# Gathers in one unrolled stream, with one column of rows in 128 fetched through SyncE

## The chip, the cores and the metric

The kernel runs on one core of one Trainium2 chip. Times are device microseconds of one execution. Before the change three runs took 10880.54, 10877.46 and 10876.42 us, median 10877.46.

## The reference

64 graphs of 128 nodes, each node a token of 128 floats, all float32. Eight residual layers follow one another, each on the layer norm of x: a graph network (a 17 tap convolution, messages, a gated recurrent unit), a mixture of 8 experts, a gated graph attention, a mixture of 6 experts, a masked attention, a **product-key memory**, a graph convolution and a mixture of 8 experts. The sixth layer is the one that matters here:

```python
kv_scores, indices = _pk(x, Wq_pk, pk_keys)            # 16 best of 16384 pairs, per token and head (8 heads)
ind = indices + offsets[None, None, :, None]
k = jnp.einsum('bnhk,bnhkd->bnhd', kv_scores, keys_table[ind])
v = jnp.einsum('bnhk,bnhkd->bnhd', kv_scores, values_table[ind])
sim = jnp.einsum('bihd,bjhd->bhij', q, k)              # then a causal softmax, attn @ v, and Wo
```

Every token needs 8 x 16 = 128 rows of a table in HBM (a row is key and value side by side, 256 floats, 1 KB), weighted and summed per head. For 64 x 128 tokens these are 1,048,576 rows, 1.07 GB.

## The kernel before

A tile is one graph: 128 tokens on 128 partitions. A group is four tiles, so there are 16 groups. For a tile, `idx_cur` holds 128 columns of row numbers, one number per token and column, and `wgt_cur` the weights.

**Gathering.** `gather_pool` (line 1128) lets GpSimd (POOL) issue one indirect DMA per column: 128 rows, one per partition, into the next of RING = 24 slots of `ring`. `sum_dve` (lines 1145, 1147, 1153) lets VectorE (DVE) multiply each landed column by its weight and add it up; the sixteenth of a head goes to `kv`. `sums_done` counts the columns summed, and POOL waits for it before it uses a slot again. There are 512 columns in a group and 8192 in all.

**Passes.** Work is software pipelined over three groups. In pass i the group "cur" goes through the first five layers and the search for its keys, the group "mid" has its columns gathered and summed and its attention turns, the group "old" has its last tile's attention ("last") and the last two layers. `one_pass` writes the order of a pass's stages out by hand, the same on every engine:

```python
parts = [(tail, "last"), (front, "l0gnn"), (front, "l0ffn"), (gather and not front, "late"),
         (front, "l1gnn"), (gather, 0), (front, "l1ffn"), (front, "l2gnn"),
         (tail, "l3gnn"), (gather, 1), (front, "search"), (gather, 2), (tail, "l3route"), (front, "early"),
         (tail and not front, "l3experts"), (True, "keep")]
```

The lookups (`lookup_dve`, line 1069 writes `idx_cur`) turn what the search found into row numbers: tiles 0 and 1 of a group at the end of its pass as cur ("early"), tiles 2 and 3 during the next pass, inside `l0ffn` and `l1ffn`. There are 18 passes: 0 without a gather, 1, a hardware loop `Fori` over 2 to 15, 16 without cur, 17 with old alone. Each pass is a block of its own: it ends with a barrier of all engines that sets all semaphores to zero. Ahead of it POOL waits until all 512 columns are summed, DVE copies x from cur to mid and from mid to old (lines 1480 and 1482), and ScalarE (ACT) copies four more buffers. SyncE (SP) loads x and the adjacency of the next group at the top of a pass (lines 1389, 1390) and stores the finished group at its end (line 1395).

**DVE's order.** Between its other instructions DVE calls `fill(n)`: n x PACE (0.8) more columns are due, and it sums them, waiting for each to land. An attention turn of tile t first sums all of t's columns.

Of the kernel before, what the change touches and what calls it, by code (L numbers as in the profile page):

```python
# [12 lines left out]
P = 128  # L28
B = 64
GRAPHS = 4  # L30
T = GRAPHS * P
GROUPS = B // GRAPHS
# [7 lines left out]
RING = 24  # L40
PER_TILE = HEADS * TOPK
NEG = 9.0e15
LOW = -3.0e38
PACE = 0.8
# [39 lines left out]
class Steps:  # L84


    def __init__(self, sem, names):
        self.sem = sem
        self.value = {n: k + 1 for k, n in enumerate(names)}
        self.count = len(names)  # L90

    def at(self, name, turn=0):

        return self.value[name] + turn * self.count


def build(nc, x_d, adj_d, table_d, wbig_d, cols_d, rows_d, b2_d, out_d):
# [3 lines left out]
    with ExitStack() as ctx:  # L101
# [40 lines left out]
        x_cur = sb("x_cur", [P, T])  # L142
        x_mid = sb("x_mid", [P, T])
        x_old = sb("x_old", [P, T])
        adj_row = sb("adj_row", [P, T])
        adjT = sb("adjT", [P, T])
        adjT_mid = sb("adjT_mid", [P, T])
        adjT_old = sb("adjT_old", [P, T])
        xn = sb("xn", [P, T])
        xnT = sb("xnT", [P, T])  # L150
        xnT_mid = sb("xnT_mid", [P, T])
# [5 lines left out]
        bn_st = sb("bn_st", [P, GRAPHS, 6])  # L157
        bn_mv = sb("bn_mv", [P, GRAPHS, 2])
        std = sb("std", [P, GRAPHS])
        rstd = sb("rstd", [P, GRAPHS])  # L160
        tmps = sb("tmps", [P, 7 * T])
        tmp = [tmps[:, k * T:(k + 1) * T] for k in range(7)]
        h1pad = sb("h1pad", [P, GRAPHS, P + 2 * PAD])

        sml = [sb(f"sml{k}", [P, GRAPHS, 8]) for k in range(5)]
        idx8 = sb("idx8", [P, GRAPHS, 8], U32)
        col4 = [sb(f"col4{k}", [P, GRAPHS]) for k in range(4)]
        expert_wT = sb("expert_wT", [8, T])

        coord, coord_sq, sq_row, coord_m2 = tmp[5][0:3, :], tmp[4][0:3, :], tmp[6][0:1, :], expert_wT[0:3, :]  # L170
# [8 lines left out]
        cand = tmp[4][:, 0:HEADS * CAND].rearrange("p (h c) -> p h c", h=HEADS)  # L179
        fscore, pos, posf, fidx = (tmp[6][:, k * PER_TILE:(k + 1) * PER_TILE].rearrange("p (h k) -> p h k", h=HEADS)  # L180
# [14 lines left out]
        xq_last = sb("xq_last", [P, P])  # L195

        ps = [ctx.enter_context(nc.psum_tensor(f"ps{k}", [P, 512], F32))[:] for k in range(8)]

        code = ps[5][:, 0:HEADS * CAND].rearrange("p (h c) -> p h c", h=HEADS)
# [4 lines left out]
        x_in = sem("x_in")  # L204
# [5 lines left out]
        sums_done = sem("sums_done")  # L210

        def steps(stage, pe, act, dve):
            return tuple(Steps(sem(f"{stage}_{e}"), n) for e, n in (("pe", pe), ("act", act), ("dve", dve)))

        LN_P, LN_A, LN_D = ["xnT"], ["std", "xnT"], ["var", "xn"]
        G0 = steps("l0gnn", ["adjT", *LN_P, "h1", "s", "sq", "conv", "dist", "msg", "nmp", "gh", "r", "z", "gi", "o"],
                   ["adjT", *LN_A, "h1", "s", "s2", "sq", "xconv", "exp", "msg", "nmp", "r", "z", "n"],
                   [*LN_D, "conv", "A", "pre_n", "o", "x"])

# [50 lines left out]
        def x_of(e, experts):  # L270
# [3 lines left out]
        F0 = moe_steps("l0ffn", ["gate"], [], [], 8, 2, 2)  # L274
        F1 = moe_steps("l1ffn", ["rh", "gate"], ["rh", "exp", "exp2"], ["max", "gap"], 6, 1, 3)
        F3 = moe_steps("l3ffn", ["gate", "xn2T"], ["exp", "std2", "xn2T"], ["max", "var2", "xn2"], 8, 4, 2)
        G1 = steps("l1gnn", [*LN_P, "hT", "h", "hA", "e", "hp"], [*LN_A, "hT", "h", "hA", "exp", "hp", "coeff"],
                   [*LN_D, "e", "att", "logit", "x"])
        G2 = steps("l2gnn", [*LN_P, "v", "q", "k", "s", "pT", "oT", "y"], [*LN_A, "v", "q", "k", "exp", "pT", "oT"],
                   [*LN_D, "s", "p", "x"])  # L280
        blk = range(8)
        PK = steps("search", [*LN_P, *[n for b in blk for n in (("q", b), ("sim", b, 0), ("sim", b, 1))]],
                   [*LN_A, *[n for b in blk for n in (("q", b), ("sim", b))]],
                   [*LN_D, *[("top", b) for b in blk], "num"])

        EARLY = steps("early", [], ["w"], [(n, g) for g in (0, 1) for n in ("gap", "idx")])
        LATE = steps("late", [], [("w", 2), ("w", 3)], [(n, g) for g in (2, 3) for n in ("gap", "idx")])
        AT = steps("attend", ["q0", "q1", "k0", "k1", "s0", "s1", "pT0", "pT1", "o0", "o1", "y"],
                   ["q0", "q1", "k0", "k1", "e0", "e1", "pT0", "pT1", "o0", "o1"],
                   ["s0", "s1", "p0", "p1", "x"])  # L290
        G3 = steps("l3gnn", [*LN_P, "agg", "h0", "h1", "y"], [*LN_A, "h0", "h1"], [*LN_D, "h", "x"])

        def v4(ap):
            return ap.rearrange("p (g d) -> p g d", g=GRAPHS)
# [16 lines left out]


        def ln_dve(dve, ch, S, x, out, fill):
            Pe, A, D = S
            for g in range(GRAPHS):
                ins = nc.vector.bn_stats(bn_st[:, g, :], tok(x, g))  # L316
            ch.link(ins)
            for g in range(GRAPHS):
                ins = nc.vector.bn_aggr(bn_mv[:, g, :], bn_st[:, g, :])  # L319
            ins.then_inc(D.sem, 1)  # L320
            fill(4)
            dve.wait_ge(A.sem, A.at("std"))
            ch.link(nc.vector.reciprocal(rstd, std))
            for g in range(GRAPHS):
                ins = nc.vector.tensor_scalar(tok(out, g), tok(x, g), bn_mv[:, g, 0:1], rstd[:, g:g + 1],  # L325
                                              ALU.subtract, ALU.mult)
            ins.then_inc(D.sem, 1)
            dve.wait_ge(D.sem, D.at("xn"))

        def ln_act(act, S, var="var"):  # L330
            Pe, A, D = S
            act.wait_ge(D.sem, D.at(var))
            nc.scalar.activation(std, bn_mv[:, :, 1], ACT.Sqrt, bias=eps_col[:, 0:1]).then_inc(A.sem, 1)

        def xnT_act(act, S, to=xnT):
            Pe, A, D = S
            act.wait_ge(Pe.sem, Pe.at("xnT"))
            nc.scalar.copy(to, ps[0]).then_inc(A.sem, 1)  # L338

        def ln_pe(pe, S):  # L340
            Pe, A, D = S
            pe.wait_ge(D.sem, D.at("xn"))
            for g in range(GRAPHS):
                ins = nc.tensor.transpose(tok(ps[0], g), tok(xn, g), ident)  # L344
            ins.then_inc(Pe.sem, 1)
# [4 lines left out]
        def bias_row(out, row, n):  # L350

            return mm(out, ones[0:1, :], row.unsqueeze(1).to_broadcast([1, GRAPHS, n]), True, False)

        def chunk(ap, k, n=P):
            return ap[:, k * n:(k + 1) * n]

# [222 lines left out]
        def l0ffn_act(act, ch, late):  # L579
# [4 lines left out]
            if late:  # L584
                weights_act(act, LATE, 2)
# [970 lines left out]
```

## Time and profile before

| | |
|---|---|
| median of three runs | 10877.46 us |
| the profiled execution's own time | 10846.49 us |
| its span, first to last instruction | 10844.6 us |
| granted TensorE clock, mean | 0.666 of 2.4 GHz |
| first gather issued, last gather issued | 342.55 us, 10729.45 us |

The profile's page gives each engine's busy time and the costliest groups of instructions. A group's line ends with the idle time of its engine just before its instructions and with what ended most of that idle time ("issue" where the profile shows nothing that was waited for). Times in the timeline count from the span's start.

### The profile page before, as it was taken

The numbers are of one execution on the slowest core, as the hardware profiler recorded it, in microseconds if no ns is written. First come the engines' busy times: TensorE is split into PE (matmuls) and PEld (weight loads), VectorE is DVE, ScalarE is ACT, GpSimd is POOL, SyncE is SP. The second block draws the span as 40 slices with busy tenths as digits, with TensorE's granted clock in tenths as the row PEclk, the third lists the DMA queues.
The fourth block names the chain that finished last, engine by engine and source line by source line (L and its number), as shares of the span: only waits on it lengthen the run. The fifth ranks groups of instructions, "written<-read, shape, count | busy, mean of one in ns | idle before, by whom it ended". The sixth has DMA issues, their size and how long they took to land. (4 is left out here: it accounts for less than half of the span.)

```text
span 10844.6 us, 94826 instructions
## 1 busy us (share of the span) xinstructions
PE 4965.3 (46%) x21440; PEld 3367.2 (31%) x21440; DVE 7695.2 (71%) x28283; ACT 2359.0 (22%) x4413; POOL 7780.2 (72%) x8205
## 2 busy tenths in 40 slices
PE   6432545354454535545364454535445364454205
PEld 3221333232333323323243333323333233333104
DVE  4775786777778676786777768676786777778644
ACT  2211222122222212222122222212222122222102
POOL 0577777777777777777777777777777777777774
PEclk7655667576666767667676666667667676666557
DMA  1233333333333333333333333333333333333332
GB/s 48 79 105 105 105 106 104 105 105 105 105 105 105 105 105 106 105 106 104 105 105 105 105 105 105 105 105 105 105 106 104 105 106 105 105 105 105 104 105 63
DMA packets 419804, 1106.17 MB, mean 102 GB/s; under 512 B 131897, under 2 KB 156609, under 8 KB 418754
## 3 DMA queue, kind: packets, MB, share of 16 engines
q0 software_dynamic: 393216, 1074.27, 34.5%
q1 hardware_dynamic: 25922, 24.91, 0.7%
q14 instruction: 478, 3.92, 0.1%
q8 instruction: 188, 3.08, 0.1%
HBM read 1094.46 MB, written 4.19 MB: 101 GB/s over the span
## 5 line engine op out<-in xcount | busy, mean ns | idle before, releaser
L1128 POOL DMA_INDIRECT ring<-in_table_dram,idx_cur x8192 | 7778.2, 949 | 2949.4 <-issue 2461.8
L1147 DVE SCALAR_TENSOR_TENSOR ps<-ring,wgt_cur,ps 128x256 f32<-128x256 f32 x7168 | 3252.9, 484 | 2115.5 <-DMA ring<-in_table_dram,idx_cur 2073.1
L348 PE MATMUL ps<-wbig,tmps 128*128 128x128 f32 (+1 forms) x8832 | 1267.3, 326 | 962.5 <-ACT tmps L968 748.2
L348 PEld LDWEIGHTS ps<-wbig,tmps 128*128 128x128 f32 (+1 forms) x8832 | 1206.6, 236 | 1561.0 <-ACT tmps L968 930.2
L348 PE MATMUL ps<-xnT,wbig 128*128 128x512 f32 (+2 forms) x1248 | 926.1, 841 | 55.6 <-ACT xnT L338 43.2
L344 PE MATMUL ps<-ident,xn 128*128 128x128 f32 x512 | 141.9, 432 | 1224.2 <-DVE xn L325 1224.2
L528 ACT ACTIVATE tmps<-ps,cols 128x512 f32<-128x512 f32 x608 | 417.8, 687 | 1064.5 <-PE ps L348 1064.5
L348 PE MATMUL ps<-xnT_mid,wbig 128*128 128x128 f32 x768 | 177.5, 425 | 854.1 <-DVE place L1012 577.6
L344 PEld LDWEIGHTS ps<-ident,xn 128*128 128x128 f32 x512 | 91.1, 216 | 1255.6 <-DVE xn L325 1251.4
L348 PEld LDWEIGHTS ps<-xnT_mid,wbig 128*128 128x128 f32 x768 | 165.8, 328 | 865.6 <-issue 853.5
L1145 DVE TENSOR_SCALAR ps<-ring,wgt_cur 128x256 f32<-128x256 f32 x512 | 238.5, 482 | 263.6 <-DMA ring<-in_table_dram,idx_cur 261.7
L1153 DVE SCALAR_TENSOR_TENSOR kv<-ring,wgt_cur,ps 128x256 f32<-128x256 f32 x512 | 240.0, 477 | 217.7 <-DMA ring<-in_table_dram,idx_cur 215.6
L973 ACT COPY simb<-ps 128x512 f32<-128x512 f32 x256 | 137.4, 589 | 1149.4 <-DVE place L1012 1086.6
L348 PE MATMUL ps<-xq_last,wbig 128*128 128x128 f32 x256 | 59.1, 424 | 684.8 <-issue 457.4
L348 PE MATMUL ps<-at_k,wbig 128*128 128x512 f32 x512 | 292.2, 655 | 111.7 <-DVE at_k L550 111.6
L348 PE MATMUL ps<-at_q,wbig 128*128 128x512 f32 x512 | 309.5, 697 | 61.8 <-DVE at_q L550 61.8
L1208 ACT ACTIVATE at_q<-ps 128x512 f32<-128x512 f32 x64 | 38.2, 597 | 1362.9 <-PE ps L348 1362.9
L348 PE MATMUL ps<-tmps 128*128 128x128 f32 x1280 | 226.6, 336 | 226.1 <-DVE tmps L840 172.1
L1063 DVE TENSOR_TENSOR simb<-ps,tmps 128x1600 f32<-128x1600 f32 (+1 forms) x192 | 327.5, 1706 | 2.3
L1066 DVE TENSOR_REDUCE tmps<-simb 128x32 f32<-128x1600 f32 (+1 forms) x192 | 326.6, 1701 | 0.2
L348 PEld LDWEIGHTS ps<-xnT,wbig 128*128 128x128 f32 (+2 forms) x1248 | 254.7, 248 | 227.0 <-issue 108.0
L348 PE MATMUL ps<-tmps,wbig 128*128 128x512 f32 x480 | 299.4, 735 | 14.6 <-DVE tmps L1283 14.6
(253 smaller groups left out, 9313.2 us busy)
## 6 DMA issues: line engine op xcount, KB each, us to landing
ring<-in_table_dram,idx_cur POOLq DMA_INDIRECT x8192, 2.7
wbig<-in_wbig_dram SPq DMA_DIRECT2D x1, 10027.0 KB, 29.1
x_cur<-in_x_dram SPq DMA_DIRECT2D x16, 256.0 KB, 3.8
adj_row<-in_adj_dram SPq DMA_DIRECT2D x16, 256.0 KB, 4.4
out_dram<-x_old SPq DMA_DIRECT2D x16, 256.0 KB, 3.0
wbig<-in_wbig_dram SPq DMA_DIRECT2D x1, 1793.5 KB
cols<-in_cols_dram SPq DMA_DIRECT2D x1, 202.5 KB
rows<-in_rows_dram SPq DMA_DIRECT2D x1, 2.6 KB
```

Source lines behind the costliest of these rows:

```text
L344: ins = nc.tensor.transpose(tok(ps[0], g), tok(xn, g), ident)
L348: return nc.tensor.matmul(out, lhsT, rhs, start=start, stop=stop, skip_group_check=True)
L528: nc.scalar.activation(hidden[n % 3], ps[n % 2], ACT.Gelu, bias=C(bias, n)).then_inc(A.sem, 1)
L973: ins = nc.scalar.copy(simb[:, b % 2, 4 * hh:4 * hh + 4, :], v4(ps[2 + hh]))
L1063: ch.link(nc.vector.tensor_tensor(look, code[:, hs, 0:n].unsqueeze(2).to_broadcast(shape), posf[:, hs, ks].unsqueeze(3).to_broadcast(shape ...
L1066: ch.link(nc.vector.tensor_reduce(fidx[:, hs, ks], look, AXX, ALU.min, apply_absolute_value=True))
L1128: pool.indirect_dma_start(ring[:, n % RING, :], None, table_d, bass.IndirectOffsetOnAxis(idx_cur[:, c:c + 1], 0))\
L1145: nc.vector.tensor_scalar(acc, ring[:, n % RING, :], w, None, ALU.mult).then_inc(sums_done, 1)
L1147: nc.vector.scalar_tensor_tensor(acc, ring[:, n % RING, :], w, acc, ALU.mult, ALU.add)\
L1153: nc.vector.scalar_tensor_tensor(out, ring[:, n % RING, :], w, acc, ALU.mult, ALU.add)\
L1208: nc.scalar.mul(at_buf[f][0], ps[at_bank[f][0]], float(P) ** -0.5).then_inc(A.sem, 1)
```

## The change

- **One stream.** All 18 passes are unrolled in one block, and the barriers between them, the clearing of semaphores, the wait for all 512 sums and the copies are gone. Each semaphore counts through the whole kernel. x, the transposed adjacency and the queries go round in 3, 3 and 2 buffers. The order of the stages stays; "last" now stands behind `l0gnn` instead of ahead of it.
- **POOL** goes from tile to tile, and waits at each for that tile's row numbers. It gathers columns 0 to 126 of each tile: 64 x 127 = 8128 gathers.
- **SP** fetches column 127: for each of a tile's 128 tokens it reads the row number from SBUF into a register and issues one transfer of 1 KB to that token's partition: 8192 of them. For that it waits for the tile's row numbers and until the tile two before is summed.
- **Sizes.** The ring has 22 slots, PACE is 0.84, and at "early" the columns due are held to 100 short of the end of mid's last tile.
- **Loads and stores** stand in SP's one order: x and adjacency of a pass, the row fetches of mid's four tiles, a wait for old's last expert, its store, a wait for that store, and then the next pass. The adjacency waits for the last use of its buffer, a pass earlier.

```diff
-RING = 24
+RING = 22
+BY_SYNC = 1
+BY_POOL = PER_TILE - BY_SYNC
-PACE = 0.8
+PACE = 0.84
+BEFORE_EARLY = 100
...
         def gather_pool(pool):
-            for n in range(GRAPHS * PER_TILE):
-                t, k, h, half = row_of(n)
-                if n % PER_TILE == 0 and t >= 2:
-                    pool.wait_ge(LATE[2].sem, LATE[2].at(("idx", t)))
-                if n >= RING:
-                    pool.wait_ge(sums_done, n - RING + 1)
...
-            pool.wait_ge(sums_done, GRAPHS * PER_TILE)
-            pool.dma_reset(range(ring_full[0].num, ring_full[-1].num + 1))
+            for t in range(B):
+                pool.wait_ge(lookup[t][2].sem, lookup[t][2].at("idx"))
+                for r in range(BY_POOL):
+                    g, (_, k, h, half) = t * BY_POOL + r, row_of(r)
+                    if g >= RING:
+                        before = g - RING
+                        pool.wait_ge(sums_done, before // BY_POOL * PER_TILE + before % BY_POOL + 1)
+                    c = h * TOPK + k
+                    pool.indirect_dma_start(ring[:, g % RING, :], None, table_d,
+                                            bass.IndirectOffsetOnAxis(lookup_slot(idx_cur, t)[:, c:c + 1], 0))\
+                        .then_inc(ring_full[g % RING], 16)
+
+        def rows_sync(sp, t):
+
+            sp.wait_ge(lookup[t][2].sem, lookup[t][2].at("idx"))
+            if t >= 2:
+                sp.wait_ge(sums_done, (t - 1) * PER_TILE)
+            for p in range(P):
+                for j in range(BY_SYNC):
+                    _, k, h, half = row_of(BY_POOL + j)
+                    c = h * TOPK + k
+                    row = sp.value_load(lookup_slot(idx_cur, t)[p:p + 1, c:c + 1], min_val=0,
+                                        max_val=HEADS * NUM_KV - 1)
+                    sp.dma_start(sync_rows[p:p + 1, t % 2, j, :], table_d[bass.ds(row, 1), :])\
+                        .then_inc(rows_full[t % 4], 16)
...
+            if r < BY_POOL:
+                g = t * BY_POOL + r
+                row = ring[:, g % RING, :]
+                dve.wait_ge(ring_full[g % RING], 16 * (g // RING + 1))
+            else:
+                row = sync_rows[:, t % 2, r - BY_POOL, :]
+                dve.wait_ge(rows_full[t % 4], 16 * P * BY_SYNC * (t // 4 + 1))
...
-        one_pass(0, True, False, False)
-        one_pass(1, True, True, False)
-        with nc.Fori(2, GROUPS) as i:
-            one_pass(i, True, True, True)
-        one_pass(GROUPS, False, True, True)
-        one_pass(GROUPS + 1, False, False, True)
...
+            def _(sp):
+                for p in range(PASSES):
+                    if p < len(groups):
+                        gr = groups[p]
+                        here = slice(gr.first, gr.first + gr.size)
+                        sp.dma_start(v4(x_of_group(gr)), x_d[here].rearrange("g n d -> n g d"))\
+                            .then_inc(x_in[p % 3], 16)
+                        if p >= 1:
+                            last, name = END_OF[p - 1]["adj"]
+                            sp.wait_ge(last.sem, last.at(name))
+                        sp.dma_start(v4(adj_row_buf[:, 0:gr.size * P]), adj_d[here].rearrange("g n m -> n g m"))\
+                            .then_inc(adj_in, 16)
+                    if p == 0:
+                        sp.dma_start(wbig[:, w_first:], wbig_d[:, w_first:]).then_inc(weights_in, 16)
+                    if 1 <= p <= len(groups):
+                        for t in groups[p - 1].tiles:
+                            rows_sync(sp, t)
+                    if p >= 2:
+                        gr = groups[p - 2]
+                        here = slice(gr.first, gr.first + gr.size)
+                        last, name = END_OF[p - 2]["l3experts"]
+                        sp.wait_ge(last.sem, last.at(name))
+                        sp.dma_start(out_d[here].rearrange("g n d -> n g d"), v4(x_of_group(gr))).then_inc(x_out, 16)
+                        sp.wait_ge(x_out, 16 * (p - 1))
...
+                def bound():
+
+                    return min(looked[0] * PER_TILE, (attended[0] + 2) * PER_TILE)
...
+                def fill(n):
+
+                    due[0] = max(min(due[0] + n * PACE, bound()), done[0])
+                    sums(int(due[0]))
...
+                    elif kind == "early":
+                        due[0] = max(min(due[0], what.first * PER_TILE - BEFORE_EARLY), done[0])
```

## Rows read from the trace of the kernel before

**Rows 1.** The page's part 1: busy time, share of the span, instructions of each engine.
```profile
PE 4965.3 (46%) x21440; PEld 3367.2 (31%) x21440; DVE 7695.2 (71%) x28283; ACT 2359.0 (22%) x4413; POOL 7780.2 (72%) x8205
```
**Rows 2.** The page's part 5: count, busy us, mean ns, idle before, releaser.
```profile
L1128 POOL DMA_INDIRECT ring<-in_table_dram,idx_cur x8192 | 7778.2, 949 | 2949.4 <-issue 2461.8
L1147 DVE SCALAR_TENSOR_TENSOR ps<-ring,wgt_cur,ps 128x256 f32<-128x256 f32 x7168 | 3252.9, 484 | 2115.5 <-DMA ring<-in_table_dram,idx_cur 2073.1
```
**Rows 3.** Who waited for whom: us in total, times, longest us.
```profile
POOL ring L1128 <- DVE ps L1147: 426.1, 1399, 0.3
...
DVE ps L1147 <- DMA ring<-in_table_dram,idx_cur: 2073.1, 2823, 2.9
DVE ps L1145 <- DMA ring<-in_table_dram,idx_cur: 261.7, 218, 8.6
DVE kv L1153 <- DMA ring<-in_table_dram,idx_cur: 215.6, 288, 1.6
```
**Rows 4.** Timeline of POOL: start us, duration us, what, idle before it.
```profile
342.55 1.10 POOL L1128 DMA_INDIRECT ring<-in_table_dram,idx_cur  x1 [339.81 <-issue]
...
982.80 0.95 POOL L1128 DMA_INDIRECT ring<-in_table_dram,idx_cur  x1 [0.30 <-issue]
988.61 0.95 POOL L1128 DMA_INDIRECT ring<-in_table_dram,idx_cur  x1 [4.86 <-issue]
...
1629.53 0.95 POOL L1128 DMA_INDIRECT ring<-in_table_dram,idx_cur  x1 [0.30 <-issue]
1638.88 0.94 POOL L1128 DMA_INDIRECT ring<-in_table_dram,idx_cur  x1 [8.40 <-issue]
...
10729.45 0.95 POOL L1128 DMA_INDIRECT ring<-in_table_dram,idx_cur  x1 [0.30 <-issue]
```
**Rows 5.** Busy by stretch (a pass in the loop): PE, PEld, DVE, ACT, POOL, clock, DMA.
```profile
1638.90:2289.40 650.50, 307.10 (x1342) 207.80 (x1341) 479.15 (x1767) 147.97 (x276) 486.19 (x512) 0.68 0.37 105
```
**Rows 6.** Timeline around the end of pass 0: row numbers, copy, wait for x.
```profile
318.46 0.29 DVE L1069 TENSOR_TENSOR idx_cur<-tmps,head_base 128x128 uint32<-128x128 f32 x1
...
338.90 0.29 DVE L1069 TENSOR_TENSOR idx_cur<-tmps,head_base 128x128 uint32<-128x128 f32 x1
...
340.30 0.43 DVE L1482 COPY x_mid<-x_cur 128x512 f32<-128x512 f32 x1
...
344.80 0.87 DVE L316 BATCH_NORM_STATS2 bn_st<-x_cur 128x6 f32<-128x128 f32 x4 [4.07 <-DMA x_cur<-in_x_dram]
```
**Rows 7.** Timeline behind the last gather.
```profile
10732.19 0.48 DVE L1153 SCALAR_TENSOR_TENSOR kv<-ring,wgt_cur,ps 128x256 f32<-128x256 f32 x1 [0.73 <-DMA ring<-in_table_dram,idx_cur]
...
10734.30 3.40 PE L348 MATMUL ps<-xq_last,wbig 128*128 128x128 f32 x16 [55.52 <-PEq L1483]
...
10737.53 1.04 PE L1178 MATMUL ps<-ident,kv 128*128 128x128 f32 x8
```
**Rows 8.** Lines 1389, 1395, 1217, 1128: duration ns or landing us, min/median/max.
```profile
L1389 SPq DMA_DIRECT2D x_cur<-in_x_dram x16: 368/373/400, 11.9 to 9438.0; - x16
L1389 SPq FUSED_REGOPS  x14: 43/43/51, 988.0 to 9437.8; - x14
L1389 SPq MOVE x_cur<-in_x_dram x14: 29/29/35, 988.1 to 9437.9; - x14
DMA to landing us min/median/max: 2.8/3.8/4.1
...
DMA to landing us min/median/max: 2.3/3.0/3.1
...
L1217 ACT ACTIVATION_READ_ACCUMULATOR at_s<-at_s,at_max x256: 185/187/188, 517.3 to 10743.0; 128x1 f32 x128
L1217 ACT ACT_TABLE_LOAD  x46: 1283/1283/1283, 511.8 to 10739.3; - x46
...
DMA to landing us min/median/max: 2.6/2.7/4.9
```
**Rows 9.** What the DMA queue of SP waited for: us in total, times, longest us.
```profile
SPq L1395 <- DVE x_old L539: 9413.5, 16, 623.8
```

More of the change, by code:

```diff
@@ L84, with __init__, at @@
 class Steps:
-    def __init__(self, sem, names):
+    def __init__(self, sem, names, base):
         self.sem = sem
[L89 to L94, printed above, removed]
+        self.value = {n: base + k + 1 for k, n in enumerate(names)}
+    def at(self, name):
+        return self.value[name]
+class Group:
+    def __init__(self, number, first, size):
+        self.number, self.first, self.size = number, first, size
+        self.tiles = range(first, first + size)
 def build(nc, x_d, adj_d, table_d, wbig_d, cols_d, rows_d, b2_d, out_d):
@@ L272, in x_of, with x_of_group, adjT_of_group, xq_of_group @@
             return ("x", e) if e < experts - 1 else "x"
[L274 to L291, printed above, removed]
+        lookup = [steps("lookup", [], ["w"], ["gap", "idx"]) for _ in range(B)]
+        attend = [steps("attend", ["q0", "q1", "k0", "k1", "s0", "s1", "pT0", "pT1", "o0", "o1", "y"],
+                        ["q0", "q1", "k0", "k1", "e0", "e1", "pT0", "pT1", "o0", "o1"],
+                        ["s0", "s1", "p0", "p1", "x"]) for _ in range(B)]
+        groups = [Group(n, sum(SIZES[:n]), size) for n, size in enumerate(SIZES)]
+        def x_of_group(gr):
+            return x_bufs[gr.number % 3][:, 0:gr.size * P]
+        def adjT_of_group(gr):
+            return adjT_bufs[gr.number % 3][:, 0:gr.size * P]
+        def xq_of_group(gr):
+            return xq_bufs[gr.number % 2][:, 0:gr.size * P]
         def v4(ap):
-            return ap.rearrange("p (g d) -> p g d", g=GRAPHS)
+            return ap.rearrange("p (g d) -> p g d", d=P)
         def tok(ap, g):
@@ L330, in ln_act @@
[L330 to L345, printed above, removed]
@@ L1485, in build, with pass_of, turn @@
[L1485 to L1490 removed]
+        ENGINES = [stages_of(gr) for gr in groups]
+        PE_OF, ACT_OF, DVE_OF, END_OF = ([e[k] for e in ENGINES] for k in range(4))
+        PASSES = len(groups) + 2
+        def pass_of(p):
+            cur = groups[p] if p < len(groups) else None
+            mid = groups[p - 1] if 1 <= p <= len(groups) else None
+            old = groups[p - 2] if p >= 2 else None
+            turns = [("attend", t) for t in mid.tiles[:-1]] if mid else []
+            late = list(mid.tiles[2:]) if mid else []
+            def turn(k):
+                return turns[k:k + 1]
+            out = []
+            out += [("l0gnn", cur)] if cur else []
+            out += [("attend", old.tiles[-1])] if old else []
+            out += [("l0ffn", cur, late[0] if late else None)] if cur else [("late", t) for t in late]
+            out += [("l1gnn", cur)] if cur else []
+            out += [("l1ffn", cur, late[1] if late[1:] else None)] if cur else []
+            out += turn(0)
+            out += [("l2gnn", cur)] if cur else []
+            out += [("l3gnn", old)] if old else []
+            out += turn(1)
+            out += [("search", cur)] if cur else []
+            out += turn(2)
+            out += [("l3route", old)] if old else []
+            out += [("early", cur, old)] if cur else [("l3experts", old)]
+            return out
@@ new lines, in build, with end_of @@
+        order = [step for p in range(PASSES) for step in pass_of(p)]
+        def end_of(step):
+            kind, what = step[:2]
+            if kind == "attend":
+                return [(attend[what][2], "x")]
+            if kind == "late":
+                return [(lookup[what][2], "idx")]
+            if kind == "early":
+                out = [(lookup[what.tiles[:2][-1]][2], "idx")]
+                return out + ([END_OF[step[2].number]["l3experts"]] if step[2] else [])
+            if kind == "l3route":
+                return []
+            return [END_OF[what.number][kind]]
```

1730 lines of the change are left out of this document (869 added, 861 removed).

## The prediction

> **What bounds the kernel now.** I read the page first. DVE is busy 71% of the span and POOL 72%, TensorE 46%, ACT 22% [rows 1]; no engine is full by its own share, so the question is which one never pauses while the others wait for it. The costliest groups answer it. POOL's 8192 gathers take 949 ns each and DVE's sums 484 ns, and DVE's idle time ahead of its sums is ended almost wholly by a landed gather [rows 2]. The waits say it the other way round: DVE waited 2073 + 262 + 216 = 2550 us for gathers, while POOL's longest wait for a sum was 0.3 us [rows 3], which is also the ordinary pause between two gathers [rows 4]. So POOL is never held by the ring. DVE keeps up with it, and everything else hangs on DVE.
>
> POOL's timeline then gives the whole span in four pieces [rows 4]. The first gather starts at 342.55, the last at 10729.45. Between them lie 8191 intervals. Fifteen are boundaries between passes: two of them stand in the rows, 982.80 to 988.61 (5.81 us) and 1629.53 to 1638.88 (9.35); the first and the last boundary are of the short kind and thirteen of the long, 133.4 us together. The other 8176 take 10386.9 - 133.4 = 10253.5 us, 1.2541 us each. So the span is 342.6 of start, 10253.5 of gathering, 133.4 of boundaries and 115.1 behind the last gather's issue: 10844.6. The profiled execution took 10846.5, 1.9 more than its span; the median of the runs, 10877.5, is 31 us (0.29%) above that. I make the sum in the span and carry the difference to the median.
>
> **The change part by part.**
>
> *One gather in 128 leaves POOL.* 64 x 1.2541 = -80.3 us, as long as POOL stays the bound. I leave 1.2541 as it is. Pass 1 is unrolled code already and ran at (982.80 - 342.55) / 511 = 1.2529 us, pass 2, the loop's first, at (1629.53 - 988.61) / 511 = 1.2542 [rows 4]; unrolling is worth at most 0.0012 x 8127 = 10 us, and I keep that for the range.
>
> *The boundaries go.* Today POOL stops at a boundary until the last column is summed, the copies are made and the barrier is through. In one stream it only needs the row numbers of the next tile. Those of tile 0 are written 24 us ahead of the end of pass 0 and those of tile 1 four us ahead of it [rows 6], and the same stage stands at the end of every pass; with 100 columns still due at its start, POOL comes to a new group's first tile after that. Tiles 2 and 3 have their lookups in l0ffn and l1ffn, and POOL reaches them two and three times 127 x 1.2541 = 159 us after it began the first. Fifteen boundaries become ordinary intervals: -(133.4 - 15 x 1.2541) = -114.6.
>
> *The start.* POOL need no longer wait for pass 0 to end. Tile 0's row numbers are written at 318.46 + 0.29 = 318.75 [rows 6], so it starts near 318.9 instead of 342.55: -23.65. It can run 22 columns ahead, 27.6 us, to 346.5. DVE's first sums stand some 2 us behind 340.3, where pass 0 ends in DVE's rows, so the ring does not fill.
>
> *The tail.* Today the last sum ends at 10732.67, then come the barrier, the queries of the last attention turn at 10734.30 and the key transposes, the first to need the sums, at 10737.53 [rows 7]. The queries no longer stand behind a barrier: 4.7 us less. Column 126 and column 127 are now both summed behind the last landing, 0.5 more [rows 2]: -4.2.
>
> *Removed and covered: nothing.* The copies (0.43 us each on DVE) and the clearing lie on engines with room: in a pass of the loop DVE is busy 479 of 650 us [rows 5]. That room of 170 us is the cover; without it every DVE microsecond would count.
>
> *The ring of 22, PACE, the cap.* A ring of 24 never held POOL for more than the 0.3 us of its ordinary pause [rows 3]. 22 slots let DVE stay away for 27.6 us; its longest wait in the rows is 8.6 us for a gather, and for x at a pass's start 4.07 [rows 3, 6]. Counting the calls, a full pass hands out 616 units of fill: 493 columns at 0.8 and 517 at 0.84, against the 512 that a pass needs. So sums are asked for slightly faster than POOL brings them, and DVE goes on waiting for landings. Nothing.
>
> *Waits added.* On POOL one per tile for the row numbers, done long before; all gathers stand behind it. On SP the store of old waits for its last expert, then for its own landing (3.0 us), and only then x of the next pass is issued (0.37) and lands 3.8 us later [rows 8]. Behind that wait stands DVE's whole next pass. 7.2 us, less the few DVE still needs to end "early", is some 4 us of DVE, as today [rows 6]; today it follows the barrier, now POOL goes on under it, covered by the 27.6 us of ring. DVE's wait for column 127 is the third, and it hangs on SP's pace.
>
> *SP's 8192 row fetches.* SP is idle now: 9413 us of waiting for the last expert [rows 9]. A transfer addressed by a register is in the trace: 373 ns for the DMA, 43 for the address, 29 for a move, 445 together [rows 8]. The read of a number from SBUF into a register is not. Below, it costs nothing: 0.445 us a token. Above, it costs the fastest landing of a DMA of this queue that the rows show, 2.3: 2.75 a token. What it is nearest to is an engine's small read inside the core, ACT's read of its accumulator, 187 ns [rows 8]; with that and some gaps I take 0.75 us. A tile needs 128 x 0.75 = 96 us of SP against POOL's 159, so it is hidden, and SP's order lets the fourth tile's rows end before the store is due. POOL stays the bound while 8192 c < 8128 x 1.2541, that is for c under 1.244 us.
>
> **The sum.** -80.3 - 114.6 - 23.65 - 4.2 = -222.7 us: 318.9 + 8127 x 1.2541 + 110.9 = 10621.9 in the span, 10623.8 as a profiled execution, and 10877.5 - 222.7 = **10655 us** against the median. Its own bounds: pace 1.2529 to 1.256 (-10, +15), start and tail 5 each, the 31 us between profile and median: 10630 to 10690.
>
> **Rivals.**
>
> *A: as summed, 10655.* For it: POOL's even timeline and its unused ring.
>
> *B: the boundaries come back as another wait, 10655 + 115 = 10770.* If DVE, with x late at a pass's start and an attention turn forced early, stays away for more than the ring's 27.6 us, POOL stops 8 us or so at each boundary again. For it: x does come later than DVE, 4.07 us [rows 6]. Against: that is a seventh of the cover. Still faster.
>
> *C: SP becomes the bound, and the kernel is slower.* One mechanism: each of 8192 tokens costs SP c, one after another, with no second read begun before the first transfer is issued, and DVE cannot sum column 127 until the tile's 128th row has landed. From c = 1.244 SP sets the pace; from 318.9 + 8192 c + 111 = 10844.6 + 22, c = 1.274, the kernel is slower by over 0.2%. Were the read like the rows' nearest load of another kind, ACT's table load of 1.283 us [rows 8], c is 1.73 and the span 14600, some 14630 against the median. For it: the bounds of c hold both sides of 1.244, and the queue shows transfers of 0.4 us with nothing to overlap them. Against: a number of 4 bytes inside the core is far nearer to 0.19 us than to a table. The Trainium skill speaks for C: "Runtime: NRT & Kernel Launch", section "The launch sequence", gives some 1.3 us to a load of registers from HBM. By an estimate from it c would be 1.75 and the span about 14,770; "DMA: Bandwidth & Descriptors", section "Latency and other measured facts", gives a tensor load a floor of some 600 ns, by which c would be about 1.05 and the sum stay. No row of this trace shows such a load, and the numbers here lie in SBUF.
>
> **How the numbers follow.** A 0.80, B 0.09, C 0.11. A and B are faster by more than 0.2% (22 us, about what a measurement of this kernel can tell from no change): 0.89. The narrow band of C between 1.244 and 1.274, where SP eats the gain, holds the time within 0.2% or just under it: 0.02. The rest of C is slower: 0.09. The range goes from A's lower end to B: 10630 to 10775, which leaves out C and little else.
>
> **What would show it.** POOL's first gather near 319, about 8128 gathers at 1.251 to 1.256 us with no interval of 5 us or more between passes, and some 111 us behind the last. POOL's waits for sums at 0.3 us; DVE's idle time still ended by landings of `ring`, not of `sync_rows`. On SP, issues of row fetches 0.6 to 1.2 us apart, with SP idle between tiles. Wrong would be: SP issuing without a pause and DVE waiting for `sync_rows` (C); POOL idle by microseconds on DVE's sums or on x at each pass's start (B); gathers longer than 949 ns beside SP's transfers, which I put at nothing and which every 10 ns would raise by 81 us.

## The result, and the profile after

The changed kernel takes 10982.19 us (median of 8 runs, 10912.03 to 10988.51); the kernel before took 10876.87 beside it (8 runs). The ratio is 1.0075, 95% interval 1.0049 to 1.0101: slower, by some 82 us in the mean. The times of the changed kernel lie at two levels, three of eight near 10914 and five near 10985; the profiled execution is of the upper one (10986.51, span 10984.6).

The page of the kernel after, busy time, the chain that ended last, and the groups that answer to [rows 2]:

```profile
PE 4948.7 (45%) x21440; PEld 3352.5 (31%) x21440; DVE 7514.8 (68%) x28299; ACT 2329.8 (21%) x4364; POOL 7768.8 (71%) x8141
...
SPq 65%; issue 17%; PE 1%; DMA 0%; DVE 0%; ACT 0%; POOL 0%; DVEq 0%
SPq L1206 44%; SPq L1208 21%; PE ps L309 1%; DMA out_dram<-x 0%; DMA sync_rows<-in_table_dram 0%; DVE tmps L382 0%; DVE x L661 0%; SPq L1451 0%; DMA ring<-in_table_dram,idx_cur 0%; SPq L1446 0%; DVE xn L456 0%; DVE ps L1230 0%; PE ps L1258 0%; POOL ring L1193 0%; PE ps L475 0%
...
L1193 POOL DMA_INDIRECT ring<-in_table_dram,idx_cur x8128 | 7766.8, 956 | 3079.8 <-issue 1797.0
L1230 DVE SCALAR_TENSOR_TENSOR ps<-ring,wgt_cur,ps 128x256 f32<-128x256 f32 x7168 | 3093.7, 483 | 920.2 <-DMA ring<-in_table_dram,idx_cur 879.3
...
L1235 DVE SCALAR_TENSOR_TENSOR kv<-sync_rows,wgt_cur,ps 128x256 f32<-128x256 f32 x64 | 30.6, 478 | 985.5 <-DMA sync_rows<-in_table_dram 973.1
```

No engine is busy for a larger share than before [rows 1], and the chain, which follows back what each last thing had waited for, is SP's queue: 65% in two of its lines and 17% in "issue", the pauses between its instructions. Line 1206 reads a row number into a register and checks it, line 1208 issues the transfer. The 64 sums of column 127 have 985.5 us of idle time ahead of them, more than the 7168 sums of gathered columns together.

The waits of the kernel after (us in total, times, longest us), against [rows 3]:

```profile
DVE kv L1235 <- DMA sync_rows<-in_table_dram: 973.1, 46, 29.6
DVE ps L1230 <- DMA ring<-in_table_dram,idx_cur: 879.3, 1215, 2.6
...
POOL ring L1193 <- DVE ps L1230: 704.0, 1930, 54.8
...
DVE bn_st L447 <- DMA x<-in_x_dram: 247.8, 15, 76.3
```

POOL, which never waited more than 0.3 us for a sum before, now waits up to 54.8 us: the ring fills while DVE stands at column 127 (up to 29.6 us) or for an x that comes late (once 76.3 us, which is where the 54.8 belong). And what the queue of SP waited for, against the 9413.5 us of [rows 9]:

```profile
SPq L1451 <- DVE col L1043: 184.9, 1, 184.9
SPq L1206 <- DVE idx_cur L385: 121.2, 1, 121.2
SPq L1462 <- DVE x L661: 111.1, 1, 111.1
SPq L1463 <- DVE x L661: 35.7, 8, 5.1
SPq L1446 <- DMA out_dram<-x: 25.7, 13, 2.5
```

Of the three waits of over 100 us two lie ahead of the first row and one behind the last. In between, the last two rows, SP waited 35.7 + 25.7 us in all. The start and the end, in the timelines of POOL (first and last gather) and of all engines behind it, against [rows 4, 7]:

```profile
320.17 1.14 POOL L1193 DMA_INDIRECT ring<-in_table_dram,idx_cur  x1 [317.43 <-DVE idx_cur L385]
...
10848.41 0.94 POOL L1193 DMA_INDIRECT ring<-in_table_dram,idx_cur  x1 [0.30 <-issue]
...
10865.89 4.04 SPq L1208 DMA_DIRECT2D sync_rows<-in_table_dram  x4
...
10870.90 0.48 DVE L1235 SCALAR_TENSOR_TENSOR kv<-sync_rows,wgt_cur,ps 128x256 f32<-128x256 f32 x1 [19.20 <-DMA sync_rows<-in_table_dram]
10871.43 1.57 PEld L1258 LDWEIGHTS ps<-ident,kv 128*128 128x128 f32 x8 [65.11 <-DVE kv L1235]
```

POOL is through at 10848, SP issues its last row at 10869.7, and the end hangs on that. What SP does is in the view of single lines (duration in ns min/median/max, first and last start in us), lines 1206 and 1208 of the kernel after:

```profile
L1206 SPq TENSOR_LOAD <-idx_cur x8192: 437/508/731, 319.9 to 10868.7; - x200
L1206 SPq FUSED_REGOPS  x8192: 152/152/178, 320.4 to 10869.3; - x200
L1206 SPq SEQ_ASSERT  x8192: 18/18/28, 320.6 to 10869.5; - x200
...
L1208 SPq FUSED_REGOPS  x8192: 42/42/42, 320.7 to 10869.5; - x200
L1208 SPq MOVE sync_rows<-in_table_dram x8192: 29/29/38, 320.8 to 10869.6; - x200
L1208 SPq DMA_DIRECT2D sync_rows<-in_table_dram x8192: 254/255/317, 320.9 to 10869.7; - x200
```

These are six instructions for a token, where the prediction counted four. One token in the chain of that kernel, in order of time (start us, us, what; "issue" is a gap between two instructions):

```profile
5586.81 0.51 SPq L1206
5587.31 0.03 issue
5587.34 0.15 SPq L1206
5587.50 0.05 issue
5587.55 0.02 SPq L1206
5587.56 0.05 issue
5587.61 0.04 SPq L1208
5587.66 0.04 issue
5587.70 0.03 SPq L1208
5587.73 0.03 issue
5587.76 0.26 SPq L1208
5588.02 0.04 issue
```

This token takes 1.25 us: 0.51 for the read, 0.17 for the bounds check (two instructions), 0.33 for address, move and issue, 0.24 of gaps. The time of a token from its read to the next one's, which the prediction calls c, is 1.278 in the mean over all tokens but those at the pass ends. It lies above the 1.244 of the prediction at which POOL stops being the bound, and rival C's formula applies. The span in its pieces: first read at 319.9, 8192 x 1.278 = 10469, some 84 of pauses at the 15 pass ends, 112 behind the last token: 10985.

The pass ends are the piece that the formula did not have. SP's timeline at a late one:

```profile
9540.84 7.00 SPq L1208 DMA_DIRECT2D sync_rows<-in_table_dram  x6
9552.61 0.42 SPq L1463 DMA_DIRECT2D out_dram<-x  x1
9554.94 0.40 SPq L1446 DMA_DIRECT2D x<-in_x_dram  x1
9555.38 0.50 SPq L1451 DMA_DIRECT2D adj_row<-in_adj_dram  x1
9556.88 12.93 SPq L1208 DMA_DIRECT2D sync_rows<-in_table_dram  x11
```

4.8 us of waiting for the last expert, 2.3 until the store has landed, 1.0 for the two loads: some 8 us in which SP does nothing for the rows (the 1.0 up to 9556.88 is the next token's own read and check). The early ones cost 1 to 4 us.

### The profile page after: what moved, and what is told of

It reads as the page before. It is cut to its first block, busy times and chain, and to the rows that moved or that the text cites. A ratio compares the mean times of both kernels' runs of the same rounds, so it can differ in the third digit from the quotient of the medians.

```text
span 10984.6 us, 143277 instructions
## 1 busy us (share of the span) xinstructions
PE 4948.7 (45%) x21440; PEld 3352.5 (31%) x21440; DVE 7514.8 (68%) x28299; ACT 2329.8 (21%) x4364; POOL 7768.8 (71%) x8141
## 4 chain that ended last, share of the span: by engine, by line
SPq 65%; issue 17%; PE 1%; DMA 0%; DVE 0%; ACT 0%; POOL 0%; DVEq 0%
SPq L1206 44%; SPq L1208 21%; PE ps L309 1%; DMA out_dram<-x 0%; DMA sync_rows<-in_table_dram 0%; DVE tmps L382 0%; DVE x L661 0%; SPq L1451 0%; DMA ring<-in_table_dram,idx_cur 0%; SPq L1446 0%; DVE xn L456 0%; DVE ps L1230 0%; PE ps L1258 0%; POOL ring L1193 0%; PE ps L475 0%
## 5 line engine op out<-in xcount | busy, mean ns | idle before, releaser
L1230 DVE SCALAR_TENSOR_TENSOR ps<-ring,wgt_cur,ps 128x256 f32<-128x256 f32 x7168 | 3093.7, 483 | 920.2 <-DMA ring<-in_table_dram,idx_cur 879.3
L309 PE MATMUL ps<-xq,wbig 128*128 128x128 f32 (+1 forms) x1280 | 456.2, 525 | 1188.4 <-DVE place L1122 857.3
L309 PE MATMUL ps<-xnT,wbig 128*128 128x512 f32 (+2 forms) x992 | 685.2, 789 | 44.9 <-ACT xnT L469 32.4
L1235 DVE SCALAR_TENSOR_TENSOR kv<-sync_rows,wgt_cur,ps 128x256 f32<-128x256 f32 x64 | 30.6, 478 | 985.5 <-DMA sync_rows<-in_table_dram 973.1
L309 PEld LDWEIGHTS ps<-xq,wbig 128*128 128x128 f32 x1280 | 261.7, 300 | 1235.2 <-DVE place L1122 861.7
L661 DVE SCALAR_TENSOR_TENSOR x<-ps,sml,x 128x128 f32<-128x128 f32 x1408 | 395.3, 343 | 154.6 <-PE ps L309 143.5
L309 PEld LDWEIGHTS ps<-tmps 128*128 128x128 f32 x1280 | 207.9, 248 | 393.3 <-DVE tmps L962 293.0
L1258 PE MATMUL ps<-ident,kv 128*128 128x128 f32 x512 | 95.2, 349 | 494.4 <-DVE kv L1235 494.4
```

What stands on the lines that cost most here:

```text
L661: ins = nc.vector.scalar_tensor_tensor(tok(x, g), tok(ps[2 + e % 2], g), sml[4][:, g, e:e + 1], tok(x, g), ALU.mult, ALU.add)
L1230: nc.vector.scalar_tensor_tensor(acc, row, w, acc, ALU.mult, ALU.add)\
L1258: ins = nc.tensor.transpose(chunk(banks[at_bank[f][1]], j), kv[:, t % 2, 4 * f + j, 0:P], ident)
```

## The experiments

My theory from here on: SP takes its instructions one after another, and the sum of those of one token is the pace of the whole kernel once it is over 1.244 us. Rivals: the 8192 small transfers hold up POOL's gathers in the DMA queues; the unrolled stream itself costs time; the loads that stand behind the rows in SP's order make the loss. The kernel before took 10853.13 us beside the first four (13 runs), 10876.0 beside e5 and e6, 10851.5 beside e7, 10850.5 beside the last three.

**e1, the bounds check away.** It leaves out the check that a row number lies between 0 and 131071, and nothing else.

```diff
-row = sp.value_load(lookup_slot(idx_cur, t)[p:p + 1, c:c + 1], min_val=0,
-                    max_val=HEADS * NUM_KV - 1)
+row = nc.values_load(lookup_slot(idx_cur, t)[p:p + 1, c:c + 1], [mybir.EngineType.SP],
+                     min_val=0, max_val=HEADS * NUM_KV - 1,
+                     skip_runtime_bounds_check_because="the lookup makes 0 to 131071")
```

> The changed kernel with the number's bounds check left out of every row fetch (one register operation of 152 ns and an assert of 18 ns, with the gaps behind them). Theory (SP's own instructions per token, 1.278 us, set the pace): a token falls to about 1.00 us, 128 tokens take 128 us against POOL's 159, POOL is the bound again and the time is about 319 + 8127 x 1.259 + 111 = 10660 us. Rival 1 (the row transfers wait in the DMA queue, SP is only held up by them): SP's time per token stays near 1.28 and the time near 10980. Rival 2 (the unrolled stream with its loads behind the rows is what costs): above 10850.

Measured: 10647.14 us, ratio 0.9807 (0.9791 to 0.9824). Faster than the kernel before by what the change was forecast to bring. In the groups, the waits and the queue of SP:

```profile
L1193 POOL DMA_INDIRECT ring<-in_table_dram,idx_cur x8128 | 7734.3, 952 | 2792.6 <-issue 1900.4
...
POOL ring L1193 <- DVE ps L1231: 497.8, 1634, 0.3
...
SPq L1464 <- DVE x L661: 1944.8, 15, 159.4
```

c is 0.985 now (reads 0.509 as before), SP waits 1945 us at the pass ends for the last expert, and POOL's longest wait for a sum is 0.3 us again. DVE waits for no row of SP's. All 8192 transfers are still there, so it was not their traffic.

**e2, the stream without SP's rows.** POOL gathers all 128 columns.

```diff
-BY_SYNC = 1
+BY_SYNC = 0
...
-                        for t in groups[p - 1].tiles:
-                            rows_sync(sp, t)
+                        pass
...
```

> One unrolled stream, ring of 22, all else as in the changed kernel, but POOL gathers all 128 columns and SP fetches no rows. Theory: the stream is worth what the prediction gave it without the 64 gathers: 319 + 8191 x 1.2545 + 111 = 10706 us, no wait of POOL over a few us. Rival 2 (the stream, the smaller ring or the in-order loads cost): above 10877.

Measured: 10717.35 us, ratio 0.9877 (0.9861 to 0.9894). First gather at 319.14, last at 10600.00, 8191 intervals of 1.2551 in the mean, 111 behind the last. So the one stream alone is worth 1.2%, and with e1 the column given to SP another 0.7%.

**e3, loads and stores from ACT.** SP keeps the rows and the weights. ACT issues a pass's x and adjacency at its start and the store at its end.

```diff
-                for p in range(PASSES):
...
-                        for t in groups[p - 1].tiles:
-                            rows_sync(sp, t)
...
+                sp.dma_start(wbig[:, w_first:], wbig_d[:, w_first:]).then_inc(weights_in, 16)
+                for t in range(B):
+                    rows_sync(sp, t)
...
+                    act.dma_start(v4(x_of_group(gr)), x_d[here].rearrange("g n d -> n g d")).then_inc(x_in[p % 3], 16)
...
```

> The changed kernel, but the loads of x and of the adjacency and the stores are issued by ACT, so that SP does nothing but row fetches. Theory (SP's time per token sets the pace, the boundaries are only the smaller rest): the pauses of SP at pass ends, some 82 us together, go, 320 + 8192 x 1.2777 + 116 = 10903 us; DVE and TensorE no longer wait for x and the adjacency. Rival 3 (the loads held behind the rows are the main loss): near 10660.

Measured: 10926.15 us (10857.02 to 10931.32, two of ten runs near 10860), ratio 1.0055 (1.0038 to 1.0072). The reads of line 1206 there:

```profile
L1206 SPq TENSOR_LOAD <-idx_cur x8192: 432/493/942, 343.1 to 10811.1; - x200
```

From the first to the last read (10811.1 - 343.1) / 8191 = 1.278 us, with no pauses in it: the pass ends are gone, the pace is not. The start is 23 us later: SP issues the weights at 11.21 us, together with ACT's first x, and DVE begins on that x at 38.64 us, against 14.36 in the changed kernel. The loss at the pass ends is real (84 us less there, 23 given back at the start), but without it the kernel is still slower than before, by 0.55%; only the two runs near 10860 come level with it.

**e4, SP's rows in odd tiles only.** 4096 rows, 8160 gathers.

```diff
+def by_pool(t):
+    return PER_TILE - BY_SYNC * (t % 2)
...
+            if t % 2 == 0:
+                return
...
```

> The changed kernel, but SP fetches column 127 of every second tile only; POOL gathers 128 and 127 columns in turn, 8160 in all. SP's instructions per token are unchanged. Theory: 164 us of SP per two tiles of 319 us are hidden, 319 + 8159 x 1.2575 + 111 = 10690 us. Rival 1 (the transfers cost in proportion to their number): half way between without any and with all of them, about 10840.

Measured: 10677.28 us, ratio 0.9838 (0.9821 to 0.9854). c is unchanged, 1.278, but SP has two tiles' time for one tile's rows and waits for DVE between them (2671.9 us for sums, 2205.1 for the last expert). POOL's longest wait for a sum is 0.3 us. Same check, same unrolling, same pace of SP, no loss: what counts is SP's total against POOL's.

**e5, each number read twice.** Built on e1; it leaves out the bounds check.

```diff
+nc.values_load(lookup_slot(idx_cur, t)[p:p + 1, c:c + 1], [mybir.EngineType.SP],
...
 row = nc.values_load(lookup_slot(idx_cur, t)[p:p + 1, c:c + 1], [mybir.EngineType.SP],
...
```

> The kernel without the bounds check, with each row number read twice (the second read is the one used). My theory: SP takes its instructions one after another, so the read alone has a price, its time from its own start to the next instruction's, 0.54 us, on top of 0.986: c = 1.53 us a token, above the 1.244 at which POOL stops being the bound. SP then sets the pace again: 320 + 8192 x 1.53 + some 80 of pauses at the pass ends + 116 = about 13,050 us, and SP issues without a pause. Rival: reads overlap (what a read costs is its latency, and a second one goes beside the first), or the check's own instructions were what the pace hung on: then c stays below 1.244 and the time stays near 10,650.

Measured: 10659.18 us, one run (10876.0 beside it). The profile shows 8192 reads, not 16384: the first one was unused and is not in the program. The run says nothing on the question and stands as a repeat of e1.

**e6, the changed kernel again.** No edit.

> The changed kernel once more, unedited. Its times so far fall at two levels, near 10,914 and near 10,985 us. If my theory holds for both levels, the difference of some 72 us is 8.8 ns more or less in each of SP's 8192 tokens, and a profile at the lower level would show a mean of some 1.269 us a token in place of 1.278, with SP issuing without a pause either way. If instead the pauses between the tiles or at the pass ends differ, the mean per token is 1.278 again and the pauses are 72 us shorter.

Measured: 10977.04 us (five runs, 10909.37 to 10987.49), ratio 1.0064 (1.0034 to 1.0093). The two levels again, two runs near 10911 and three near 10982; its profile was of the upper one, with c 1.278 as before. What sets the level is open. At either the kernel is slower than the 10876.0 beside it.

**e7, both reads used.** As e5, the address made of both; it leaves out the bounds check.

```diff
+once = nc.values_load(lookup_slot(idx_cur, t)[p:p + 1, c:c + 1], [mybir.EngineType.SP],
...
 row = nc.values_load(lookup_slot(idx_cur, t)[p:p + 1, c:c + 1], [mybir.EngineType.SP],
...
-sp.dma_start(sync_rows[p:p + 1, t % 2, j, :], table_d[bass.ds(row, 1), :])
+sp.dma_start(sync_rows[p:p + 1, t % 2, j, :], table_d[bass.ds((row & once).with_bounds(
+    min_val=0, max_val=HEADS * NUM_KV - 1), 1), :])
```

> The kernel without the bounds check, with each row number read twice and the transfer addressed by the bitwise AND of the two reads, so that both are needed (in the run before, the first read was not in the program: 8192 loads, as with one). My theory: SP takes its instructions one after another. The second read adds 0.547 us from its start to the next instruction's, the AND some 0.08 to 0.09 as the other register operations: c = 0.986 + 0.547 + 0.085 = 1.62 us a token (1.53 if the AND costs nothing), above the 1.244 at which POOL stops being the bound. Time 320 + 8192 x 1.62 + some 80 at the pass ends + 116 = about 13,790 us (13,050 with c at 1.53); SP issues without a pause and DVE waits for sync_rows. Rival: a read's 0.5 us is latency, a second read goes beside the first, and c stays under 1.244: then the time stays near 10,650.

Measured: 11668.24 us, one run. The two reads, by line:

```profile
L1206 SPq TENSOR_LOAD <-idx_cur x8192: 432/510/719, 316.7 to 11554.2; - x200
...
L1209 SPq TENSOR_LOAD <-idx_cur x8192: 266/274/301, 317.2 to 11554.8; - x200
```

SP is the bound again, (11554.2 - 316.7) / 8191 = 1.372 us a token with the pass ends, and the kernel 817 us slower than the one before. So SP's instructions do set the time. But I had the second read at 0.547 and it takes 0.274, and some 0.03 to the next: 1.62 - 0.24 = 1.38. A read has no single price: the one right behind a transfer's issue takes 0.51, the one behind another read half of that.

**e8, four reads, then four transfers.** The changed kernel, its bounds check kept; only SP's order is changed.

```diff
+AT_ONCE = 4
...
-            for p in range(P):
+            for p in range(0, P, AT_ONCE):
...
-                    row = sp.value_load(lookup_slot(idx_cur, t)[p:p + 1, c:c + 1], min_val=0,
-                                        max_val=HEADS * NUM_KV - 1)
-                    sp.dma_start(sync_rows[p:p + 1, t % 2, j, :], table_d[bass.ds(row, 1), :])
...
+                    rows = [sp.value_load(lookup_slot(idx_cur, t)[q:q + 1, c:c + 1], min_val=0,
+                                          max_val=HEADS * NUM_KV - 1) for q in range(p, p + AT_ONCE)]
+                    for q, row in zip(range(p, p + AT_ONCE), rows):
+                        sp.dma_start(sync_rows[q:q + 1, t % 2, j, :], table_d[bass.ds(row, 1), :])
...
```

> The changed kernel with its bounds check, but SP reads and checks the row numbers of four tokens and then issues their four transfers. In the run before, a read right behind a transfer's issue took 0.50 us and a read right behind another read 0.27. Theory 1, the issue ahead makes the read slow: here three reads of four stand behind no issue, so c = (0.546 + 3 x 0.306)/4 + 0.205 + 0.071 + 0.089 + 0.063 + 0.303 = 1.10 us, under 1.244: POOL is the bound again and the time is near e1's, 10,650. Theory 2, a read is fast only with another read directly ahead of it: the check stands between the reads here, c stays near 1.28 and the time near 10,980. Theory 3, an issue that stands behind another issue is slower by what the reads gain: c near 1.28 too, but with reads of 0.27 us in the trace.

Measured: 10637.77 us (two runs), ratio 0.9804 (0.9784 to 0.9823). SP's two lines:

```profile
L1207 SPq TENSOR_LOAD <-idx_cur x8192: 260/273/722, 317.1 to 10430.9; - x200
...
L1210 SPq DMA_DIRECT2D sync_rows<-in_table_dram x8192: 224/225/323, 319.7 to 10432.9; - x200
```

The same 49152 instructions in another order, and c falls from 1.278 to 1.060, below the threshold; POOL is the bound and the kernel is 2% faster than before. Taken apart by what stands ahead: the reads behind an issue take 0.533, those behind a check's last instruction 0.269. So a fast read needs no other read directly ahead of it (theory 2 as put). Theory 3 falls too: an issue behind another issue is shorter, 0.225 against 0.255, which is about half of the difference to the expected 1.10.

Theory 1 gave the right order of c, but that the issue ahead is what makes a read slow isn't shown. In e4, SP often stands still before a tile's first read; this one starts 151 us after the last issue:

```profile
L1218 SPq TENSOR_LOAD <-idx_cur x1: 443/443/443, 4485.8 to 4485.8; - x1
```

The 22 reads of e4 that come more than 10 us after an issue take 0.444 in the median. An issue right ahead is then worth some 0.07 to 0.09 us; the rest of the way down to 0.27 is seen only where another read stands shortly ahead, with at most its check in between.

**e9, one column and a half by SP.** Four reads and then four transfers, two columns in odd tiles, a ring of 20 slots; it leaves out the bounds check.

```diff
-RING = 22
+RING = 20
...
+def by_sync(t):
+    return 1 + t % 2
...
+def by_pool(t):
+    return PER_TILE - by_sync(t)
...
```

> No bounds check, four reads and then four transfers, and SP takes two columns of every odd tile and one of every even one (12288 rows; POOL 8096 gathers; ring of 20). By the reads of 0.50 and 0.27 us c = (0.526 + 3 x 0.306)/4 + 0.079 + 0.063 + 0.297 = 0.80, with the slow tokens some 0.82: 192 x 0.82 = 157 us in two tiles' mean against POOL's 126.5 x 1.256 = 158.9, so POOL just stays the bound: 319 + 8096 x 1.256 + 117 + 2 = about 10,607 us, 40 below the kernel without the check. If c is above 0.82 SP is the bound again: 320 + 12288 c + 80 + 116, 10,840 at 0.84; with c unchanged at 0.986, 12,630.

Measured: 10621.76 us (10621.56 to 10625.06), ratio 0.9789 (0.9772 to 0.9805). c is 0.80; SP just keeps up, and this is the fastest version. It gains 17 us on e10 where 40 were expected. 19 of the rest are one stall:

```profile
918.67 0.94 POOL L1208 DMA_INDIRECT ring<-in_table_dram,idx_cur  x1 [0.30 <-issue]
939.20 0.94 POOL L1208 DMA_INDIRECT ring<-in_table_dram,idx_cur  x1 [19.59 <-DVE ps L1248]
```

It stands where the first group's rows end and the third group's x is loaded, as in the changed kernel: SP works through the first group's 768 rows without a pause, 768 x 0.80 = 614 us from 321 to 935, x stands behind them, and DVE waits for it (38.5 us).

**e10, e1 again**, beside e8 and e9; it leaves out the bounds check.

> The kernel without the bounds check once more, on the same chip as the two before it, to hold them against. Theory: POOL is the bound, 10,650 us as before (10,647 and, with the dead read, 10,659).

Measured: 10638.98 us (10635.24 to 10641.94), ratio 0.9806 (0.9789 to 0.9822), as e1. e9's four times lie all below e10's four.

## Why the prediction was wrong, point by point

**The price of a token failed.** The step is "SP's 8192 row fetches", with c = 0.75. The text put the read at ACT's 187 ns "and some gaps"; what the runs showed in its place, per token:

| | predicted | measured |
|---|---|---|
| issue, address, move | 0.445 | 0.255 + 0.042 + 0.029 = 0.326 |
| read of the number | 0.187 | 0.508 |
| bounds check | not counted | 0.152 + 0.018 = 0.170 |
| gaps between instructions | 0.12 | 0.24, six gaps |
| c | 0.75 | 1.25 in the ordinary token, 1.278 in the mean |

The issue was taken too dear; the read, the check and the gaps were taken too cheap or not at all. The bounds check is the part that could have been seen: the call in the diff carries `min_val` and `max_val`, and I counted the read as one instruction. It decides the sign by itself, as e1 shows: 0.29 us a token, from 1.278 to 0.985. The gaps could be estimated too: the trace before has them between the three instructions of an x load, some 0.04 us each, and every further instruction brings one more.

The choice between ends far apart was made by likeness ("a number of 4 bytes inside the core"), and that was the wrong likeness. On the size of the read, the Trainium skill's "DMA: Bandwidth & Descriptors", section "Latency and other measured facts", was the nearest thing there was: it gives a tensor load a floor of some 600 ns. The reads here lie below that floor, 508 ns (0.54 us start to start) in the changed kernel and 0.27 us close behind another read. By an estimate from that page alone c was 1.05, and the sum would have stayed; with the check and the gaps as measured it is 1.46, over the threshold. The same line of that page goes on: "Compiler 4× unrolls by default to amortize", and I passed that over. It does not say how such loads stand to one another; where reads stand close together, in e7 and e8, they take 0.27 us, which fits it. The 1.3 us that the Trainium skill's "Runtime: NRT & Kernel Launch", section "The launch sequence", gives for registers from HBM is not what a read from SBUF takes here.

**Rival C was the right mechanism.** Its threshold of 1.244 us held on both sides: 0.985 and 1.060 below it (e1, e8), with POOL waiting no more than 0.3 us for a sum; 1.278 and 1.37 above it (the change, e7), with SP pausing only at the pass ends. Its break-even of 1.274 was a little too high, since it left out SP's own pauses at the pass ends. The prediction called those 4 us "covered by the 27.6 us of ring". They are, while POOL is the bound; when SP is, its pauses count one by one, 84 us. With them the break-even is at 1.274 - 84/8192 = 1.264. The loss against e1 follows: 319.9 + 8192 x 1.278 + 84 + 112 against 319.1 + 8127 x 1.2563 + 116.8, 339 us, and the spans differ by 10984.6 - 10645.5 = 339. The chance of 0.11 for C was too low, for a price of which the trace showed nothing and whose bounds I had put on both sides of the threshold.

**Case A was right wherever SP stays below the threshold.** Forecast was 10655 against 10877.5, a ratio of 0.9796; e1 measured 0.9807, e8 0.9804. Term by term in e1: the first gather at 319.09 (forecast 318.9), no interval over 2.22 us between passes (the 114.6 us of boundaries are gone), POOL's pace 1.2563 (forecast 1.2541, bound 1.256), 116.8 behind the last gather (forecast 110.9). The last two make e1's span 24 us longer than the 10621.9 of the sum. e2 confirms the boundaries, the start and the tail without SP's rows: 111.1 behind the last gather, ratio 0.9877 against a forecast of (10655 + 80.3) / 10877.5 = 0.9869.

**The ring, PACE, the order of stages, the waits on POOL: nothing, as forecast.** In e1, e2, e4 and e8 POOL's longest wait for a sum is 0.3 us.

**Rival B did not happen as put, but has a trace.** No boundary came back while SP had room. Where it has none, x of the next pass is late, because it stands behind SP's rows. In the changed kernel SP's timeline around the start of the third group's pass, and DVE's:

```profile
974.09 0.41 SPq L1446 DMA_DIRECT2D x<-in_x_dram  x1
```

```profile
977.32 0.87 DVE L447 BATCH_NORM_STATS2 bn_st<-x 128x6 f32<-128x128 f32 x4 [76.28 <-DMA x<-in_x_dram]
```

The first group's 512 rows take 512 x 1.278 = 654 us from 319.9, x is issued behind them, DVE stood 76 us for it, and POOL's 54.8 us is the part that the ring did not cover. The other fourteen waits for x are 12 us in the mean, (247.8 - 76.3) / 14, against the 4.07 of [rows 6].

**Gathers beside SP's transfers.** I had put the contention at nothing: 956 ns in the change, 952 in e1, 951 in e2, against 949 before. Between e1 and e2, with and without SP's transfers, lies 1 ns. The longer gathers, 954 to 956 ns, stand in the runs in which SP sets the pace (the change, e3, e6, e7); why wasn't looked into, and POOL is not the bound there.

## What to carry to other kernels

Before work is moved to an idle queue, count every instruction that one unit of it issues there, the ones that a call's arguments imply (a bounds check) and the gaps of some 0.04 us between them too, and hold the product against the engine that sets the pace. A margin that hangs on a price that no row shows is worth one experiment: here 0.034 us a token over the threshold, and SP's pauses with it, decided between 2% faster and 0.75% slower. In a run of register reads and transfers, put the reads together and the transfers together.

## What the runs showed of the hardware

A read from SBUF into a register by SP takes 0.51 to 0.53 us right behind a transfer's issue, 0.44 after a wait with no issue for 10 us or more (e4), and 0.27 behind another read, directly or with only its check in between (e7, e8). A transfer's issue takes 0.255 behind a read and 0.225 in a row of issues. Why a read is fast close behind another one wasn't looked into.

In the changed kernel 381 of the 8192 tokens take about 0.32 us longer than the others, one in 21 or 22: the gaps between their instructions are 0.09 to 0.10 us instead of 0.03 to 0.05. Two tokens behind such a one there are 129 whose read takes 0.15 us longer. In e1 (four instructions a token instead of six) the first kind comes once in 32 tokens, 254 times. In SP's instructions both spacings are about 128, and for every 128 of them the queue named "instruction" moves one packet. Its line on the profile's pages of the change, e1 and e2 (packets, MB, share):

```profile
q14 instruction: 779, 6.38, 0.2%
...
q14 instruction: 651, 5.33, 0.2%
...
q14 instruction: 396, 3.24, 0.1%
```

From the change to e1 SP has 2 x 8192 = 16384 instructions less and the queue 128 packets less, from the change to e2 it is 49215 and 383. In time they go together too: of the 381 tokens 98% have a packet of this queue start within 2.7 us of their own start, of the ordinary ones 14%; and 98% of the 129 reads start less than 1 us behind such a packet, against 5%. So these tokens go with the delivery of SP's instructions; what in it holds SP up the traces do not show. It adds 0.017 us a token, some 143 us in all. The two levels of the changed kernel's time, some 70 us or 9 ns a token apart, are open; neither profile caught the lower one.
